# The turn of a network on one NeuronCore: the first layer's statistics get tiles of their own and a place among the later layers

**Trace summary.** How to read it: one execution, slowest core, us unless ns; L and a number is a source line. 1 busy time by engine, 2 the same in 40 slices (tenths; PEclk the granted TensorE clock), 3 DMA queues, 4 the chain that set the end, 5 groups by cost and what they waited for, 6 DMA issues and landing times. The chain is left out here.

```text
span 4465.0 us, 51955 instructions
## 1 busy us (share of the span) xinstructions
PE 2963.0 (66%) x14556; PEld 1983.4 (44%) x14556; DVE 2876.0 (64%) x5759; ACT 1505.4 (34%) x2642; POOL 2839.4 (64%) x3177
## 2 busy tenths in 40 slices
PE   5775444444444888888755555655677777776799
PEld 4553222222224666666544444444644444443533
DVE  8988666666654666667454545544377787777354
ACT  4541111111113666666433333333233343333200
POOL 7757888888874333333278777777777777777000
PEclk9887767776767999989855555555877787777899
DMA  5542222222223543453222222222744444454799
GB/s 169 203 155 18 19 19 19 19 19 19 19 17 117 187 174 129 163 186 134 83 40 35 36 36 35 36 37 36 277 104 118 118 127 116 114 168 128 279 421 385
DMA packets 238863, 503.96 MB, mean 113 GB/s; under 512 B 146192, under 2 KB 146704, under 8 KB 204944
## 3 DMA queue, kind: packets, MB, share of 16 engines
q1 hardware_dynamic: 87400, 438.00, 25.8%
q0 software_dynamic: 150528, 64.35, 15.2%
q10 hardware_dynamic: 808, 0.17, 0.0%
HBM read 308.52 MB, written 193.83 MB: 113 GB/s over the span
## 5 line engine op out<-in xcount | busy, mean ns | idle before, releaser
L627 POOL DMA_INDIRECT agg_tab<-v_buf,to_i x392 | 653.6, 1667 | 211.2 <-issue 147.5
L543 POOL DMA_INDIRECT y_tab<-v_buf,to_i x392 | 637.0, 1625 | 180.8 <-issue 126.5
L1288 PE MATMUL bank<-blk,e_buf 128*64 128x512 f32 x784 | 284.5, 890 | 534.3 <-DVE e_buf L788 534.3
L1050 ACT ACTIVATE v_buf<-bank 128x256 f32<-128x256 f32 (+1 forms) x296 | 134.4, 455 | 1201.7 <-DMA agg_tab<-v_buf,to_i 513.2
L537 POOL DMA_INDIRECT area<-in_x,end_i x392 | 431.8, 1102 | 120.6 <-issue 113.9
L620 POOL DMA_INDIRECT area<-agg_tab,end_i x392 | 421.0, 1074 | 121.5 <-issue 118.4
L620 POOL DMA_INDIRECT area<-x_tab,end_i x392 | 393.9, 1005 | 130.2 <-issue 111.5
L806 DVE TENSOR_REDUCE m_stat<-area 128x8 f32<-128x512 f32 x400 | 266.0, 681 | 296.1 <-ACT area L1118 287.2
L1250 PE MATMUL bank<-ident,area 128*128 128x128 f32 x2000 | 291.8, 298 | 187.2 <-DVE area L813 187.1
L1288 PEld LDWEIGHTS bank<-blk,e_buf 128*64 128x64 f32 x784 | 86.1, 201 | 697.9 <-issue 638.1
L578 POOL TENSOR_SCALAR m_stat<-m_stat 128x32 f32<-128x32 f32 (+1 forms) x400 | 95.8, 240 | 467.8 <-DVE m_stat L806 399.3
(11 more groups left out here) (197 smaller groups left out, 6432.2 us busy)
## 6 DMA issues: line engine op xcount, KB each, us to landing
agg_tab<-wide SPq DMA_DIRECT2D x52, 992.0 KB, 12.0
area<-y_tab SPq DMA_DIRECT2D x48, 1024.0 KB, 7.5
y_tab<-wide SPq DMA_DIRECT2D x24, 1024.0 KB, 4.2
area<-in_x SPq DMA_DIRECT2D x24, 1024.0 KB, 8.2
x_tab<-area SPq DMA_DIRECT2D x24, 1024.0 KB, 4.3
blk<-agg_tab SPq DMA_DIRECT2D x24, 1024.0 KB, 7.3
blk<-x_tab SPq DMA_DIRECT2D x48, 512.0 KB, 3.6
blk<-agg_tab SPq DMA_DIRECT2D x48, 512.0 KB
```

Of the source, the lines that this page charges most:

```text
L543: g.indirect_dma_start(out=y_tab[:, :], out_offset=bass.IndirectOffsetOnAxis(ap=to_i[:, e, t:t + 1], axis=0), in_=vals[:, t // GT % 2, t % ...
L627: g.indirect_dma_start(out=agg_tab[i][:, :], out_offset=bass.IndirectOffsetOnAxis(ap=to_i[:, 0, t:t + 1], axis=0), in_=vals[:, (i * EG + t ...
L1288: last = t_.matmul(psum[2 + h][e * D:(e + 1) * D, 0:4 * P], hw[:, b, 2 * h + k, 1 - e, :], a_same[h][:, 2 * e + k, :], start=k == 0, stop= ...
```

**Old kernel.**

| what | value |
|---|---|
| median of 3 runs | 4455.2 us (4453.67 to 4465.34) |
| profiled execution | 4467.42 us, span 4465.0 us |
| mean granted TensorE clock | 0.759 |
| PE busy | 2963.0 us (66%) |
| VectorE (DVE) busy | 2876.0 us (64%) |
| ScalarE (ACT) busy | 1505.4 us (34%) |
| GpSimd (POOL) busy | 2839.4 us (64%) |
| 1,960 to 2,040 us, in the network: PE, DVE, ACT, POOL busy | 67.88, 56.46, 50.48, 30.30 us of 80.00, granted clock 0.94 |

**Computes.**

```python
mi = segment_sum(ew * x[start], end)
mo = segment_sum(ew * x[end], start)
h = concatenate([mi, mo, x], axis=1)
for W, b, g, be in four_layers:
    h = tanh(_layer_norm(h @ W + b, g, be))
x = x + h
```

**Modification.** The loop over eight steps is written out stage by stage in all four programs. The squares of a first layer go to the tile `blk`, their sums and roots to `m_first`, with semaphores of their own. On ScalarE and VectorE they stand ahead of the squares and sums of (stream 0, layer 3) for stream 0 of the next turn and ahead of those of (stream 1, layer 3) for stream 1, so in the 6th and 7th step; layers are counted from 0. At the turn's start the scaling and the transposes of stream 0's first layer come ahead of the scaling and transposes of stream 1's last. Stream 1 is transposed back, its input added and its first layer scaled beside stream 0's second layer (l = 1).

```diff
@@ names of the tiles
         m_stat = sb("m_stat", [128, 2, 4, Q * GC])
+        m_first = sb("m_first", [128, 2, 4, Q * GC])
...
@@ -598,13 +584,27 @@
                 step(scaled(t, t, -0.5, 1.5))
                 times(y, y, t).then_inc(done, 1)
 
+            def layer_root(u, l, j):
+                if exists(j, u):
+                    waits((S[f"m_zss{u}"], inner(l, j, Q - 1)))
+                    inv_std(m_stat[:, u, :, :], S[f"m_rstd{u}"])
+
+            def first_root(u, j):
+                if exists(j, u):
+                    waits((S[f"m_fss{u}"], Q * j + Q))
+                    inv_std(m_first[:, u, :, :], S[f"m_frs{u}"])
+
             def m_turn(j, jp):
                 step.begin(j)
-                for k in range(STEPS):
-                    if unit(k, j):
-                        u, l, jb = unit(k, j)
-                        waits((S[f"m_zss{u}"], nth(l, jb, Q - 1)),)
-                        inv_std(m_stat[:, u, :, :], S[f"m_rstd{u}"])
+                if isinstance(j, int) and j == 0:
+                    first_root(0, 0)
+                    first_root(1, 0)
+                for l in (1, 2):
+                    for u in range(2):
+                        layer_root(u, l, j)
+                for u in range(2):
+                    first_root(u, j + 1)
+                    layer_root(u, 3, j)
 
             by_pairs(pool, TURNS, m_turn, ahead=3)
             step.phase()
@@ -801,43 +801,69 @@
 
 
 
-            def reduce_sq(u, l, j, q):
-                dve.wait_ge(S[f"m_zsq{u}"], nth(l, j, q))
-                v.tensor_reduce(out=m_stat[:, u, 0, q * GC:(q + 1) * GC], in_=cols(z_sq[u][:, q * W:(q + 1) * W]),
-                                axis=AX.X, op=ALU.add).then_inc(S[f"m_zss{u}"], 1)
+            def row_sums(u, l, j, q):
+                if exists(j, u):
+                    dve.wait_ge(S[f"m_zsq{u}"], inner(l, j, q))
+                    v.tensor_reduce(out=m_stat[:, u, 0, q * GC:(q + 1) * GC],
+                                    in_=cols(z_sq[u][:, q * W:(q + 1) * W]), axis=AX.X, op=ALU.add)\
+                        .then_inc(S[f"m_zss{u}"], 1)
+
+            def first_sums(u, j):
+                if exists(j, u):
+                    for q in range(Q):
+                        dve.wait_ge(S[f"m_fsq{u}"], Q * j + q + 1)
+                        v.tensor_reduce(out=m_first[:, u, 0, q * GC:(q + 1) * GC],
+                                        in_=cols(blk[u][:, q * W:(q + 1) * W]), axis=AX.X, op=ALU.add)\
+                            .then_inc(S[f"m_fss{u}"], 1)
 
             def scale(u, l, j, q):
-                dve.wait_ge(S[f"m_rstd{u}"], LAYERS * j + l + 1)
-                wait(dve, S[f"m_zt{u}"], nth(l, j, q) - Q)
-                z = y_in[u][:, q * W:(q + 1) * W] if l == 0 else psum[4 * u + q][:, :]
-                v.tensor_tensor(out=cols(z_nrm[u][:, q * W:(q + 1) * W]), in0=cols(z),
-                                in1=b8(m_stat[:, u, 3, q * GC:(q + 1) * GC]), op=ALU.mult)\
-                    .then_inc(S[f"m_zn{u}"], 1)
+                if exists(j, u):
+                    if l:
+                        dve.wait_ge(S[f"m_rstd{u}"], (LAYERS - 1) * j + l)
+                    else:
+                        dve.wait_ge(S[f"m_frs{u}"], j + 1)
+                    wait(dve, S[f"m_zt{u}"], nth(l, j, q) - Q)
+                    z = psum[4 * u + q][:, :] if l else y_in[u][:, q * W:(q + 1) * W]
+                    stat = m_stat if l else m_first
+                    v.tensor_tensor(out=cols(z_nrm[u][:, q * W:(q + 1) * W]), in0=cols(z),
+                                    in1=b8(stat[:, u, 3, q * GC:(q + 1) * GC]), op=ALU.mult)\
+                        .then_inc(S[f"m_zn{u}"], 1)
+
+            def add_input(u, j, jp):
+                if exists(j, u):
+                    dve.wait_ge(S[f"m_x{u}{jp}"], 8 * j - 8 * jp + final(j, u))
+                    for q in range(Q):
+                        c = slice(q * W, (q + 1) * W)
+                        dve.wait_ge(S[f"m_back{u}"], Q * j + q + 1)
+                        v.tensor_tensor(out=x_in[jp][u][:, c], in0=psum[4 * u + q][:, :],
+                                        in1=x_in[jp][u][:, c], op=ALU.add).then_inc(S[f"m_out{u}"], 1)
 
             def m_turn(j, jp):
-                for k in range(STEPS):
-                    u, l, _ = due(k, j)
-                    this, before = unit(k, j), unit(k - 1, j)
+                for q in range(Q):
+                    scale(0, 0, j, q)
+                add_input(0, j - 1, 1 - jp)
+                for q in range(Q):
+                    scale(1, 3, j - 1, q)
+                for q in range(Q):
+                    row_sums(0, 1, j, q)
+                    scale(1, 0, j, q)
+                add_input(1, j - 1, 1 - jp)
+                for l in (1, 2):
                     for q in range(Q):
-                        if this and l:
-                            reduce_sq(*this, q)
-                        if before:
-                            scale(*before, q)
-                    if l == 0 and exists(j - 1, u):
-                        for q in range(Q):
-                            c = slice(q * W, (q + 1) * W)
-                            dve.wait_ge(S[f"m_back{u}"], Q * (j - 1) + q + 1)
-                            if q == 0:
-                                dve.wait_ge(S[f"m_x{u}{1 - jp}"], 8 * j + 8 * jp - 16 + final(j - 1, u))
-                            v.tensor_tensor(out=x_in[1 - jp][u][:, c], in0=psum[4 * u + q][:, :],
-                                            in1=x_in[1 - jp][u][:, c], op=ALU.add).then_inc(S[f"m_out{u}"], 1)
-                    soon = coming(k + 1, j)
-                    if soon:
-                        for q in range(Q):
-                            reduce_sq(*soon, q)
-
-            for q in range(Q):
-                reduce_sq(0, 0, 0, q)
+                        row_sums(1, l, j, q)
+                        scale(0, l, j, q)
+                    if l == 2:
+                        first_sums(0, j + 1)
+                    for q in range(Q):
+                        row_sums(0, l + 1, j, q)
+                        scale(1, l, j, q)
+                first_sums(1, j + 1)
+                for q in range(Q):
+                    row_sums(1, 3, j, q)
+                    scale(0, 3, j, q)
+
+            for u in range(2):
+                first_sums(u, 0)
             by_pairs(dve, TURNS, m_turn, ahead=3)
             step.phase()
 
@@ -1113,34 +1139,47 @@
 
             act.wait_ge(S["loads_g"], 16 * 4 * LAYERS)
 
-            def square(u, l, jb, q, z):
-                wait(act, S[f"m_zss{u}"], nth(l, jb, q) - Q)
-                a.activation(z_sq[u][:, q * W:(q + 1) * W], z, ACT.Square).then_inc(S[f"m_zsq{u}"], 1)
-
-            def first_squares(u, jb):
-                act.wait_ge(S[f"m_y{u}"], 16 * jb + final(jb, u))
-                for q in range(Q):
-                    square(u, 0, jb, q, y_in[u][:, q * W:(q + 1) * W])
+            def squares(u, l, j):
+                if exists(j, u):
+                    for q in range(Q):
+                        act.wait_ge(S[f"m_z{u}"], inner(l, j, q))
+                        wait(act, S[f"m_zss{u}"], inner(l, j, q) - Q)
+                        a.activation(z_sq[u][:, q * W:(q + 1) * W], psum[4 * u + q][:, :], ACT.Square)\
+                            .then_inc(S[f"m_zsq{u}"], 1)
+
+            def first_squares(u, j):
+                if exists(j, u):
+                    act.wait_ge(S[f"m_y{u}"], 16 * j + final(j, u))
+                    for q in range(Q):
+                        wait(act, S[f"m_fss{u}"], Q * (j - 1) + q + 1)
+                        a.activation(blk[u][:, q * W:(q + 1) * W], y_in[u][:, q * W:(q + 1) * W], ACT.Square)\
+                            .then_inc(S[f"m_fsq{u}"], 1)
+
+            def tanhs(u, l, j):
+                if exists(j, u):
+                    for q in range(Q):
+                        act.wait_ge(S[f"m_zt{u}"], nth(l, j, q))
+                        a.activation(h_t[u][:, q * W:(q + 1) * W], psum[4 * u + q][:, :], ACT.Tanh,
+                                     bias=shift[:, l:l + 1], scale=gain[:, l:l + 1]).then_inc(S[f"m_h{u}"], 1)
 
             def m_turn(j, jp):
-                for k in range(STEPS):
-                    this, before = unit(k, j), unit(k - 1, j)
-                    if this and this[1]:
-                        u, l, jb = this
-                        for q in range(Q):
-                            act.wait_ge(S[f"m_z{u}"], (LAYERS - 1) * Q * jb + Q * (l - 1) + q + 1)
-                            square(u, l, jb, q, psum[4 * u + q][:, :])
-                    if before:
-                        u, l, jb = before
-                        for q in range(Q):
-                            act.wait_ge(S[f"m_zt{u}"], nth(l, jb, q))
-                            a.activation(h_t[u][:, q * W:(q + 1) * W], psum[4 * u + q][:, :], ACT.Tanh,
```

(104 more changed lines are left out.)

**Estimate beforehand.** TensorE was taken to pace the network stage. Per turn, minus 8 us in the stretch, plus 2.4 and 2.2 given back, net about minus 3.4; over 12 boundaries minus 41, opening plus 3: 4,417 us (4,392 to 4,440).

**Effect.** New time over old: 0.9924, so faster.

The changed kernel takes 4430.34 us (median of 5 runs, 4417.26 to 4433.01) against 4460.13 us before (5 runs, 4453.67 to 4467.29): a ratio of 0.9924, 95% interval 0.9907 to 0.9942. That is faster by 0.76%, some 30 us in the medians. The profiled execution took 4429.41 us.

The account below looks back on a forecast made before the run.

Parts of the forecast that it names:

- the opening: Start of the network stage, ahead of the turns: it gets longer and costs about 3 us back, once.
- the delay of the 7th step: 7th step of a turn: the extra sums make the instructions behind them finish about 1.1 us later.
- step behind the product of stream 0's second layer: Stream 1's addition waits there for the interleaved sums: about 10.7 instead of 8.3 us, plus 2.4 a turn.
- sums in the 6th step: Four extra sums only partly fill VectorE's 2.78 us gap; the eight instructions behind finish about 1.1 us later.
- whole turn: One turn of the network stage, 65.3 us before; net about minus 3.4 us a turn.
- What the change gives back: Losses against the shorter stretch: plus 2.4 and plus 2.2 us a turn, and about 3 for the opening.
- The stretch before: Last product to next turn's first in the kernel before: 18.3 us, TensorE idling 2.74 and 2.08 in it.
- The stretch after: Same place with the change: next turn's product starts some 10 us after the last one instead of 18.3.
- The granted clock: TensorE's clock fell in some turns, with idle time before; a denser stretch could spare a few us.
- The strongest way to the other side: Late neighbouring roots: three steps lose 3.3 us each instead of 1.1, 1.1 and 2.4; turn 2 us longer, about 4,479 us.

**Why the prediction was right, and which term was mis-sized.**

The forecast was 4,417 us (4,392 to 4,440), the measured median is 4430.34, and the gain was 30 us where 38 were forecast from a median of 4455.2. Direction and mechanism were right; the size was too large. A turn gained 2.06 us where 3.4 were forecast, and that the time still fell inside the range owes something to chance: the opening cost 0.1 us instead of 3, and one turn of the kernel before was 5.2 us longer than the others in the profiled execution, which the sum didn't contain.

The main cause, shown: the squares, sums and roots of the first layers have left the stretch between the turns, where TensorE starves. With only that part of the change a turn takes 63.19 us against 64.9 before and 62.84 with all of it, so 1.7 of the 2.06 us come from it. Taking stream 0's first layer ahead of stream 1's last adds 0.95 (62.24 us a turn), and stream 1's return behind the product takes back 0.6 (62.84). With the new order kept and the statistics put directly ahead of their use, a turn needs 76.8 us and the kernel 4602.5 in its single run; VectorE then waits 4.48 and 4.08 us a turn for the first layers' roots.

The two groups of statistics didn't pay alike. In the order of before, the four sums of stream 0 and the wait for their squares put 4.5 us ahead of the scaling of stream 1's last layer; without them VectorE waits 3.96 us there for that layer's root instead. The sums of stream 1 and their wait put 3.3 us ahead of stream 0's first scaling, and that time was saved whole. Each group costs 1.0 us at its new place. This is read from the traces; no run moved one group alone.

Step by step, per turn:

| step | forecast | measured |
|---|---|---|
| stretch from the last product to the next turn's first, before | 18.3 | 17.76 |
| the same after, with the delay of the 7th step in it | 10.0 + 1.1 | 12.24 |
| step behind the product of stream 0's second layer, against a regular one of 8.28 | +2.4 | +2.46 |
| sums in the 6th step | +1.1 | +1.02 |
| whole turn | -3.4 | -2.06 |

The forecast took 18.3 less 10.0 as 8; unrounded its terms give -3.7.

- *What the change gives back* was forecast well, but for the opening (0.1 us, forecast as 3). VectorE's gap of 2.78 us in front of a step's sums looks wide enough for four more sums of 2.46 us, but the squares that they need come 2.08 us into it. So 9.30 us instead of 8.28 pass between the two products. The return of stream 1 behind a product makes that step 10.74 us long.
- *The stretch before* was read from a place where TensorE's granted clock was down once more than usual: the 16 transposes ahead of the product took 3.48 us there and 2.52 in another turn, and the stretch 18.3 us against 17.76. Over 1,450 to 2,100 us only two turns had a stretch above 18 us. The forecast counted 0.5 us a turn that the others didn't have.
- *The stretch after* was the mis-sized term that weighs most: 12.24 us, not 11.1. The root of stream 1's last layer ran late. One of its instructions on GpSimd, usually 0.22 us, took 2.39 to 2.40 us in each of eleven turns, exactly beside stream 0's four first scalings, which the change brings forward to this place and which read two operands from SBUF. The next scaling then waited 1.35 us. With the scaled operand read from PSUM instead, the instruction took 0.22 us, the wait was gone and a turn took 61.39 us instead of 62.84; the stretch was 10.79 us (1565.00 to 1575.79), close to the 11.1 of the forecast. The Trainium skill, page "SBUF — State Buffer", section "Who interferes with whom", says that a VectorE instruction with two SBUF inputs contends with a GpSimd instruction that reads SBUF. By that rule, the trace agrees: 2.40 us with both inputs in SBUF, 0.22 with one.
- *The granted clock* gave a few microseconds, as forecast, but not as it was pictured. The forecast had it fall in some turns; in the kernel before it fell in every one, to 0.50 (1.2 instead of 2.4 GHz) behind a pause of 2.75 us, and stayed up behind the next pause of 2.81 us. In one turn it fell a second time, behind a pause of 2.91 us, for some 14 us: four products took 2.08 us instead of 1.16, and the turn 70.1 us instead of 64.9. That is 5.2 us in the two profiled executions. What the usual fall costs in the kernel before, no run isolates; with only the statistics moved it came in every second turn, and the turns took 63.18 to 63.20 us with it and without. In the changed kernel TensorE's longest pause in a turn was 1.39 us, and the clock stayed at 1.00. That the shorter pauses are the reason fits these rows, and no run changed the pauses alone. How often other executions have a turn with a second fall stays open.
- *The strongest way to the other side* was a delay of 3.3 us in each of three steps, from roots that come late. It didn't come: the step with stream 1's return loses 2.46 us and the two steps with the extra sums 1.0 each.

Not all of the change pays. With stream 1 transposed back and added ahead of the product again, as before, a turn takes 62.24 us, 0.6 less than in the changed kernel: the stretch grows by 1.76 us, but the next step gives back 2.46. The whole time, 4432.08 us, can't show that (ratio 0.9929, 0.9907 to 0.9951, against 0.9924), the turns in the trace can.

**What to carry to other kernels.**

Statistics that need nothing of the current step belong where the helping engine has a gap, and in tiles of their own, so that their root is ready when the pacing engine would starve; here that gave 1.7 us of 64.9. Ask of each group what would stand in its old place once it is gone: one of the two left a wait of 3.96 us for another root, and only the other saved its full time. Count an inserted group from when its input arrives, not from the width of the gap: 2.46 us of sums in a gap of 2.78 still cost 1.0 us. And before moving an instruction, look at what the other engines do at its new place, and read the baseline stretch from several turns, not from one.

**What the runs showed of the hardware.**

Four VectorE instructions in a row with both operands in SBUF (2.48 us together) held one GpSimd instruction for nearly all of their time, 2.40 us instead of 0.22, in eleven turns: it got in between none of the four. In the twelfth turn, at the same place, the same instruction started 0.08 us after the scalings instead of 0.16, took 0.67 us, and VectorE's four took 2.60. In the kernel before, where a root met four such scalings too, GpSimd did get in between: two instructions took 0.48 and 0.42 us and the next two 1.21 together instead of 0.57, while the four on VectorE took 2.56 us instead of 2.47.

```profile
1908.22 0.48 POOL L578 TENSOR_SCALAR m_stat<-m_stat 128x32 f32<-128x32 f32 x1 [2.00 <-DVE m_stat L806]
1908.88 0.42 POOL L578 TENSOR_SCALAR m_stat<-m_stat 128x32 int32<-128x32 int32 x1 [0.19 <-POOL m_stat L578]
1909.39 1.21 POOL L581 TENSOR_TENSOR m_stat<-m_stat 128x32 f32<-128x32 f32 x2
```

Why the same two kinds of work give way to each other in one case and not in the other, the runs don't settle. Additions with one operand in PSUM, beside the rest of the same root, held nothing: GpSimd's two following instructions took the usual 0.57 us.

TensorE's granted clock and its pauses, from 1,450 to 2,100 us: with two pauses of 2.1 to 2.9 us in each turn (the kernel before) it fell in every turn, and with one of 2.2 (only the statistics moved) in every second one. With none over 1.4 us (the changed kernel, that with the return put back, and that with the operand in PSUM) it averaged 1.00, and with pauses of 6 and 10 us (statistics directly ahead of their use) 0.87.
